# Second norm's scale and shift moved from VectorE into a third TensorE product per tile, for node rows and the second edge pass

**Trace summary.** How to read it: one execution, slowest core, us unless ns; L and a number is a source line. 1 busy time by engine, 2 the same in 40 slices (tenths; PEclk the granted TensorE clock), 3 DMA queues, 4 the chain that set the end, 5 groups by cost and what they waited for, 6 DMA issues and landing times.

```text
span 2698.4 us, 49663 instructions
## 1 busy us (share of the span) xinstructions
PE 1927.9 (71%) x9351; PEld 1616.7 (60%) x9351; DVE 2405.2 (89%) x10909; ACT 1960.5 (73%) x6192; POOL 1234.0 (46%) x1489
## 2 busy tenths in 40 slices
PE   3777588877887777676666666666777777589895
PEld 2776456555555555565555555556666666477674
DVE  6999889999999999899999999998999999666664
ACT  2888578888888888766666666667777777477775
POOL 0000176666666664044434434422565562066665
PEclk9878689999999999555555555555555555598987
DMA  5222133343434343233333333332555553266663
GB/s 167 87 89 92 37 97 108 113 122 113 124 111 125 113 120 107 83 112 122 122 119 121 122 121 116 122 98 87 163 153 157 158 154 108 79 166 163 164 159 90
DMA packets 413091, 322.48 MB, mean 120 GB/s; under 512 B 270482, under 2 KB 400301, under 8 KB 412801
## 3 DMA queue, kind: packets, MB, share of 16 engines
q1 hardware_dynamic: 381365, 288.58, 35.0%
q0 software_dynamic: 31584, 32.51, 5.7%
HBM read 182.14 MB, written 161.66 MB: 127 GB/s over the span
## 4 chain that ended last, share of the span: by engine, by line
DVE 33%; ACT 28%; PE 27%; issue 9%; DMA 1%; SPq 1%; DVEq 0%; POOL 0%; ACTq 0%; POOLq 0%
PE q L1028 14%; DVE bn_all L1450 7%; PE tp L1023 7%; ACT node_a L877 5%; ACT node_u L898 4%; ACT node_h L884 3%; ACT ut L872 3%; PE tp L1115 3%; DVE sums L1609 3%; DVE node_x L1559 2%; ACT edge_h L884 2%; ACT edge_a L877 2%; DVE edge_x L1559 2%; DVE e_u L1795 2%; PE q L1162 2%
## 5 line engine op out<-in xcount | busy, mean ns | idle before, releaser
L1028 PE MATMUL q<-w,ut 97*128 97x96 f32 x2354 | 457.5, 356 | 169.5 <-ACT ut L872 130.3
L872 ACT COPY ut<-tp 97x512 f32<-97x512 f32 (+1 forms) x590 | 336.8, 598 | 292.9 <-PE tp L1023 291.6
L1028 PEld LDWEIGHTS q<-w,ut 97*128 97x128 f32 x2354 | 399.8, 257 | 224.2 <-ACT ut L872 177.9
L1023 PE MATMUL tp<-ident,node_u 128*97 128x128 f32 x784 | 188.8, 383 | 421.9 <-ACT node_u L898 299.2
L877 ACT ACTIVATE node_a<-q,rstd_all 128x96 f32<-128x96 f32 x1568 | 395.4, 347 | 94.9 <-PE q L1028 94.2
L1023 PEld LDWEIGHTS tp<-ident,node_u 128*97 128x97 f32 x784 | 140.5, 233 | 480.8 <-ACT node_u L898 341.8
L1028 PE MATMUL q<-w1n,ut 97*128 97x96 f32 x1960 | 373.3, 355 | 1.8 <-ACT ut L872 1.8
L1028 PEld LDWEIGHTS q<-w1n,ut 97*128 97x128 f32 x1960 | 352.4, 269 | 3.1 <-ACT ut L872 3.1
L671 POOL DMA_INDIRECT zs<-z_dst,ixr x196 | 255.2, 1302 | 136.5 <-DMA zs<-z_src 69.3
L884 ACT ACTIVATE node_h<-node_x,node_nb,rstd_all 128x96 f32<-128x96 f32 x784 | 303.6, 468 | 6.8 <-DVE node_nb L1509 6.8
L671 POOL DMA_INDIRECT edge_x<-in_x_dram,ixr x196 | 256.9, 1311 | 89.2 <-issue 68.2
(11 more groups left out here) (287 smaller groups left out, 4554.4 us busy)
## 6 DMA issues: line engine op xcount, KB each, us to landing
node_x<-in_x_dram SPq DMA_DIRECT2D x196, 192.0 KB
out_dram<-node_o SPq DMA_DIRECT2D x196, 192.0 KB, 2.0
sum_tab<-sums SPq DMA_DIRECT2D x98, 192.0 KB, 1.9
hs<-h_src SPq DMA_DIRECT2D x98, 192.0 KB, 3.2
xd<-src_rows SPq DMA_DIRECT2D x25, 512.0 KB, 3.5
z_src<-edge_a SPq DMA_DIRECT2D x49, 196.0 KB, 2.6
z_dst<-ad SPq DMA_DIRECT2D x49, 196.0 KB, 2.7
zs<-z_src SPq DMA_DIRECT2D x49, 196.0 KB, 2.5
```

Of the source, the lines that this page charges most:

```text
L872: nc.scalar.copy(ut[0:n, k, :], TPS[k][0:n, :]).then_inc(ready.sem, 1)
L1023: i = pe.transpose(TPS[k][0:n, g * P:(g + 1) * P], rows[:, g, :], ident[:, :])
L1028: i = pe.matmul(qv(k, g), ut[0:w.shape[0], k, g * P:(g + 1) * P], w[:, :], start=True, stop=True)
```

**Old kernel.**

| What | Value |
|---|---|
| median of 3 runs | 2698.74 us |
| profiled execution, its own time | 2700.19 us |
| its span | 2698.4 us |
| VectorE (DVE) busy | 2405.2 us, 89% |
| ScalarE (ACT) busy | 1960.5 us, 73% |
| TensorE (PE) busy | 1927.9 us, 71% |
| mean granted TensorE clock | 0.713 |
| L1543 scale by g1, node rows, x784 | 245.2 us, 313 ns each |
| L1559 residual, node rows, x784 | 208.7 us, 313 ns each |
| L1532 shift by be1, node rows, from 1500 to 1800 us | 553 ns each, one per step |
| L872 copy of a transposed unit out of PSUM | 598 ns each |

**Task.**

```
h = relu(layernorm(x))
x = x + two layers of: tanh(segment_sum(norm * (h @ W)[src]) + b), then LN(.) * g + be
h = relu(layernorm(x))
x = x + gated edge messages averaged by target
```

**Modification.**

`a2` gets one more column, the standard deviation. TensorE transposes `a2` and multiplies it with a new matrix `w1z`, which holds the centring, `g1` and `be1`. VectorE then takes the product from PSUM, multiplies by the reciprocal deviation and adds the row of `x`, in one instruction per group of 128. The separate scaling and shift are dropped. The row of `x` is loaded a second time, straight into `x1`, as nothing copies it there any more. ScalarE copies one more transposed unit per step. For node rows the first and second product now share a PSUM bank (`product(0, ...)` twice), and their third uses the other. The second edge pass gets the same treatment, and four unused products per step; the first pass keeps five, and other steps have none. The node pipeline is one step longer.

```diff
-END = NU + 6
+END = NU + 7
+            dve.scalar_tensor_tensor(out=w1z[0:D, :], in0=ident[0:D, 0:D], scalar=-1.0 / D, in1=g1b[0:D, :],
+                                     op0=ALU.add, op1=ALU.mult)
...
+            def load_residual(u):
+                if u.within(NU):
+                    if (u - R).exists:
+                        sp.wait_ge(node.s_o.sem, node.s_o.upto(u - R))
+                    sp.dma_start(node.x1[:, u.slot], node_rows(x, u)).then_inc(node.x1_in[u.slot], 16)
...
# ScalarE, per step
-                if c is node and (t - 5).within(n):
...
-                    relu_x1(c, 0, G, t - 5, t)
+                if c is node and (t - 4).within(n):
+                    copy_ut(0, DA, c.s_tp3, c.s_ut3, t - 4, 4)
                 if t.within(n):
...
                     tanh(c.a1[:, t.slot, :, 0:D], k, c.rstd[0][:, w, 0:G], c.s_q1, c.s_a1, t)
+                if c is node and (t - 6).within(n):
...
+                    relu_x1(c, 0, G, t - 6, t)
...
-                    tanh(c.a2[:, (t - 2).slot], k + 1, c.rstd[1][:, w, 0:G], c.s_q2, c.s_a2, t - 2)
+                    tanh(c.a2[:, (t - 2).slot], 0 if c is node else k + 1, c.rstd[1][:, w, 0:G], c.s_q2, c.s_a2, t - 2)
...
# TensorE, per step
+            def node_chain(t):
+                c, n, a1, a2 = node, NU, t - 2, t - 4
+                if t.within(n):
+                    pe.wait_ge(c.s_relu.sem, c.s_relu.upto(t))
+                    pe.wait_ge(c.s_u.sem, c.s_u.upto(t))
+                    turn(c.u[:, t.c % 2], 0, DA, c.s_tp1)
+                if a1.within(n):
+                    pe.wait_ge(c.s_a1_std.sem, c.s_a1_std.upto(a1))
+                    turn(c.a1[:, a1.slot, :, 0:DA], 1, DA, c.s_tp2)
+                if t.within(n):
+                    pe.wait_ge(c.s_ut1.sem, c.s_ut1.upto(t))
+                if a2.within(n):
+                    pe.wait_ge(c.s_a2_std.sem, c.s_a2_std.upto(a2))
...
+                    turn(c.a2[:, a2.slot], 0, DA, c.s_tp3)
+                if t.within(n):
...
+                    product(0, w0, c.s_q1)
+                if a2.within(n):
+                    pe.wait_ge(c.s_ut3.sem, c.s_ut3.upto(a2))
+                    if (a2 - 1).exists:
+                        pe.wait_ge(c.s_x1.sem, c.s_x1.upto(a2 - 1))
+                    product(1, w1z, c.s_q3, of=4)
+                if a1.within(n):
+                    pe.wait_ge(c.s_ut2.sem, c.s_ut2.upto(a1))
+                    if t.within(n):
+                        pe.wait_ge(c.s_a1.sem, c.s_a1.upto(t))
...
+                    product(0, w1n, c.s_q2, of=1)
...
                 if (s - S1).within(EU):
-                    busy(s)
-                chain(node, 0, s, NU)
+                    busy(s, 5)
+                elif (s - S2).within(EU):
+                    busy(s, 4)
+                node_chain(s)
...
+                if k.within(EU + 1):
+                    pe.wait_ge(e2.s_a2_std.sem, e2.s_a2_std.upto(k))
+                    turn(e2.a2[:, k.slot, :, 0:DA], 3, DA, e2.s_tp3, mk)
...
+                    product(3, w1z, e2.s_q3, mk)
...
# VectorE
                 for g in range(G):
-                    series(s, 1 + g)
-                    if beside:
-                        scaled(node, u, 1, G, w, g)
-                series(s, 5)
-                if (s - 2).within(NU):
-                    add_be1(node, s - 2)
+                    series(s, 2 + g)
+                    if rows:
+                        if g == 0:
+                            dve.wait_ge(node.x1_in[u.slot], node.x1_in.upto(u))
+                            dve.wait_ge(node.s_q3.sem, node.s_q3.upto(u))
+                        i = product_row(node, u, 1, 1, g)
...
+                    if held and g < G - 1:
+                        hold_link(k, G - 2 - g)
                 series(s, 6)
...
+            def product_row(c, u, q, b, g):
+
+                o = G if c is node else 0
+                return dve.scalar_tensor_tensor(out=c.x1[:, u.slot, g, :], in0=qv(q, g),
+                                                scalar=c.rstd[b][:, u.c % 2, o + g:o + g + 1], in1=c.x1[:, u.slot, g, :],
+                                                op0=ALU.mult, op1=ALU.add)
```

More of the change, by code:

```diff
@@ L211, in build @@
         w1e = sb("w1e", [DZ, D])
+        w1z = sb("w1z", [DA, D])
         wa = sb("wa", [P, 2 * D])
@@ L270, in __init__ @@
             def __init__(self, name, step0, columns, sets):
-                self.x = ring(name + "_x") if name != "e2" else edge.x
+                self.x = ring(name + "_x") if name != "e2" else None
                 self.u = ring(name + "_u", DA if name != "e2" else DZ, 2)
                 self.a1 = ring(name + "_a1", DZ) if name != "e2" else None
-                self.a2 = ring(name + "_a2", D) if name != "e2" else edge.a1[:, :, :, 0:D]
+                self.a2 = ring(name + "_a2", DA if name == "node" else D) if name != "e2" else edge.a1
                 self.x1 = ring(name + "_x1") if name != "e2" else edge.x1
@@ L283, in __init__ @@
                 self.nb = sb(name + "_nb", [P, 2, G])
-                self.z = sb(name + "_z", [P, G, D])
+                self.z = sb(name + "_z", [P, G, D]) if name == "edge" else None
                 self.loaded = (ring_sems(name + "_loaded") if name != "e2"
@@ L293, in __init__ @@
                 self.s_h = sem(name + "_h") if name != "e2" else s_rowin.again(1)
-                self.s_z = sem(name + "_z") if name != "e2" else s_cntin.again(1)
+                self.s_z = None if name == "node" else sem(name + "_z") if name != "e2" else s_cntin.again(1)
                 self.s_tp1, self.s_ut1, self.s_q1 = (sem(f"{name}_{k}") for k in ("tp1", "ut1", "q1"))
@@ L300, in __init__ @@
                     self.s_relu = sem(name + "_relu")
-                self.s_xb = sem(name + "_xb") if name != "e2" else s_falls.again(1)
+                self.s_xb = None if name == "node" else sem(name + "_xb") if name != "e2" else s_falls.again(1)
+                if name == "node":
+                    self.x1_in = ring_sems("node_x1_in")
+                    self.s_a2_std, self.s_tp3, self.s_ut3, self.s_q3 = (
+                        sem(f"node_{k}") for k in ("a2_std", "tp3", "ut3", "q3"))
+                if name == "e2":
+                    self.s_a2_std, self.s_tp3, self.s_ut3, self.s_q3 = (
+                        k.again(EU) for k in (edge.s_a1_std, edge.s_tp2, edge.s_ut2, edge.s_q2))
                 if name != "edge":
@@ L337, in build @@
         hd3, sums3 = xd, sums
-        eg3, ab3, ex3, ln3 = node.z, node.h[:, 0], edge.z, node.h[:, 1]
+        eg3, ab3, ex3, ln3 = edge.u[:, 0, :, 0:D], node.h[:, 0], edge.z, node.h[:, 1]
         firsts, masked, masked2 = (msg[:, :, :].rearrange("p g d -> p (g d)")[:, k * P:(k + 1) * P]
@@ L419, in build @@
         in3_loaded = hd_stored.again((0, EU + 1, 16))
-        sum3_stored = sum_stored.again((0, EU, 16))
+        sum3_stored = rows_in.again((0, EU, 16))
         s_ix3, s_ixput3 = s_ix1.again(EU), s_now.again(2 * SEARCH)
         s_tp3, s_ut3, s_q3 = (c.again(EU) for c in (edge.s_tp1, edge.s_ut1, edge.s_q1))
-        s_tanh3, s_abs3, s_ea3, s_ln3 = (c.again(EU) for c in (edge.s_a1, edge.s_ut2, edge.s_a2, edge.s_h))
+        s_tanh3, s_ea3, s_ln3 = (c.again(EU) for c in (edge.s_a1, edge.s_a2, edge.s_h))
+        s_abs3 = e2.s_ut3.again(EU + 1)
         s_m3, s_gt3 = s_msg.again(EU), edge.s_x1.again(EU)
@@ L550, in load2, with load_residual2 @@
                     sp.dma_start(zd2[:, u.slot, 0:n, :], edge_rows(z_dst, u)).then_inc(zd2_loaded[u.slot], 16)
+            def load_residual2(u):
+                if u.within(EU + 1):
+                    n = 1 if u.j is None and u.c == EU else G
                     if (u - R).exists:
-                        sp.wait_ge(e2.s_xb.sem, e2.s_xb.upto(u - R))
-                    sp.dma_start(e2.x[:, u.slot, 0:n, :], edge_rows(x_dst, u)).then_inc(e2.loaded[u.slot], 16)
+                        sp.wait_ge(e2.s_o.sem, e2.s_o.upto(u - R))
+                    sp.dma_start(e2.x1[:, u.slot, 0:n, :], edge_rows(x_dst, u)).then_inc(e2.loaded[u.slot], 16)
             def load_overlay(u):
@@ L868, in _, with copy_ut @@
         def _(act):
-            def copy_ut(k, n, before, ready, u):
+            def copy_ut(k, n, before, ready, u, to=None):
                 act.wait_ge(before.sem, before.upto(u))
-                nc.scalar.copy(ut[0:n, k, :], TPS[k][0:n, :]).then_inc(ready.sem, 1)
+                nc.scalar.copy(ut[0:n, k if to is None else to, :], TPS[k][0:n, :]).then_inc(ready.sem, 1)
             def tanh(to, k, scale, before, ready, u, n=G):
@@ L926, in chain @@
                     tanh(c.a1[:, t.slot, :, 0:D], k, c.rstd[0][:, w, 0:G], c.s_q1, c.s_a1, t)
+                if c is node and (t - 6).within(n):
+                    if (t - 8).exists:
+                        act.wait_ge(c.s_o.sem, c.s_o.upto(t - 8))
+                    relu_x1(c, 0, G, t - 6, t)
                 if (t - 2).within(n):
-                    if (t - 2 - R).exists:
```

(122 more changed lines are left out.)

64 lines of the change are left out of this document (20 added, 44 removed).

**Forecast.** VectorE looked like the bound, but after step 141 a TensorE and ScalarE loop was as long. Losses of 157, 30, 7 and 25 us less a 64 us gain were summed to +155 us; forecast 2845 us, range 2610 to 2890.

**Outcome.** New time over old: 1.0675, so slower.

The changed kernel is slower: median 2884.30 us of 4 runs (2881.21 to 2887.28) against 2701.38 us of 4 runs before, a ratio of 1.0675 with a 95% interval of 1.0653 to 1.0698. The profiled execution has a span of 2880.4 us, 182.0 us more than before.

A forecast was written before the change was run, and what follows sets the result against it.

The forecast's parts named there:

- The tail: Node steps after the second edge pass: about 57 steps at 2.75 us were to lose 157 us.
- a ring of TensorE's work, second tanh and next relu: After step 141: 5.57 us TensorE work, 2.75 us added, 2.23 us waiting for ScalarE, making 10.55 us a step.
- The strongest way to the other side: After step 141 longer bursts lift the clock, loop 6.5 us, time about 2580 us; chance of faster overall 0.27.
- The second edge pass: Unused products lift the clock from 0.50 towards 0.96, so VectorE's relief counts: 1.3 us on 49 steps, -64 us.
- VectorE's relief: Work VectorE loses: four rows, about 1.0 us, and a shift, about 0.5 us; some 1.3 us a step.
- The first edge pass: ScalarE and TensorE run in turn with hardly any slack; copy and product add perhaps 0.5 us a step, +25 us.
- The sum: All terms over the whole kernel, stated as +155 us; the time predicted was 2845 us.
- the drain steps behind the two edge passes: Drain steps after both edge passes were to lose about 30 us.
- the extra step: The one step added to the node pipeline was to lose 7 us.

**Why the prediction was right in the outcome, and where its steps were off.**

The forecast was 2845 us, slower, in a range of 2610 to 2890; measured were 2884.3 us, 6 us inside its upper end. The main cause of the loss is the third set of four transposes and four products for each unit of node rows, put into a ring of TensorE and ScalarE that already set the step: after the second edge pass a step grew from 7.80 to 10.33 us, and that stretch lost 152.3 of the 182.0 us. With the node rows' part left out and the second edge pass's part kept, the kernel took 2669.7 us, 1.1% less than before; with both it is 6.7% more. A second ring, made by moving ScalarE's relu behind the first tanh, closed last in the changed kernel; with that ring cut the kernel still took 2874.2 us and the step 10.25 us, so the third set is enough by itself. No run had the third set without the other edits for the node rows.

- **The tail.** The prediction said that after the second edge pass a ring of TensorE's work, second tanh and next relu sets the step, and that it grows from 7.80 to 10.55 us. The step measured 10.33 us. The sizes were right: with one VectorE addition moved out of the way this ring stood bare, 8.08 us of TensorE (5.57 before the change) and 2.17 us of ScalarE, 10.25 us, at a granted clock of 0.50 as before the change. In the changed kernel itself the clock was 0.66 and this ring took only about 8.8 us; another ring set the step there. So the mechanism is borne out, but that the forecast step came so near to the measured one is in part luck.
- **What it missed there** is the second ring, which set the step of the changed kernel. ScalarE's relu of the finished rows was moved behind the first tanh, and VectorE's `node_o`, the addition that needs that relu, stands at the head of the series from which the next deviation comes. VectorE waited 3.84 us in a step at that place. In the trace of the changed kernel this was the ring that closed last. Taking away this ring alone, by moving the addition to a later place, gave 10 us: the clock fell to 0.50 and the first ring grew to the same length. Lifting the clock to 1.00 with three unused products a step, and nothing else, gave 96 us; `node_o` then held the step at 8.77 us, and the tail was still 66.7 us longer than before the change. Both together, with one store also put later in SyncE's order, gave 166 us, to 2718.4 us, with the tail down to 512.8 us from 671.6 (519.3 before the change). Where a second ring closes as soon as the first is cut, both must be cut. The Trainium skill's page "Perfetto Trace Analysis" (Per-engine timelines) describes VectorE and ScalarE as strict first-in, first-out engines. The trace agrees: the series' next instruction behind `node_o` had had its operand since 2112.0 us and started only at 2116.35, behind `node_o`.
- **The strongest way to the other side** was that longer bursts lift the clock in the tail and so make the time about 2580 us. The clock did rise part of the way, to 0.66, and the step was no shorter than at 0.50 (10.33 for 10.25 us), because the ring through `node_o` held it. Even at a clock of 1.00 the step was 8.77 us with that ring in place, more than the 7.80 before.
- **The second edge pass.** A gain of 64 us was predicted, 1.3 us a step; 55.8 were measured, 1.14 us a step. (The prediction itself had put VectorE's relief in this pass at twice 1.3 us, and then counted it once.) The reason given, that the clock is lifted and VectorE's relief then counts, needs splitting. With that pass's part alone 30.4 us were gained with the unused products and 29.5 without them, at clocks of 0.86 and 0.52: that is VectorE's relief, and the clock is worth nothing to it. The other 25 us came with the node rows' part, and only there do the unused products matter: without them the changed kernel took 84 us more. The Trainium skill's page "TensorE: Matmul & The Clock Gate" (Part 1) says that the throttled clock is the default and that activity releases it. The runs agree: the same pass showed 0.99 with the unused products and 0.64 without.
- **The first edge pass** was put at +25 us and measured +47.2. The term was mis-sized: an addition of 0.5 us a step was assumed, and it was about 1.0 us on average. The lines below show TensorE in one step of it, first before and then after: from the node rows' first transpose to the edge rows' it is 5.79 us instead of 3.95, as the new transposes wait for ScalarE's copy and the new product follows them. The later part gives back 0.57, so this step grows from 14.84 to 16.11 us.

```profile
900.02 0.60 PE L1023 MATMUL tp<-ident,node_u 128*97 128x128 f32 x4
...
903.97 0.60 PE L1023 MATMUL tp<-ident,edge_u 128*97 128x128 f32 x4
...
910.54 4.49 PE L1115 MATMUL tp<-ut,ident 97*128 97x512 f32 x10
...
914.86 0.60 PE L1023 MATMUL tp<-ident,node_u 128*97 128x128 f32 x4
```

```profile
909.92 0.60 PE L1048 MATMUL tp<-ident,node_u 128*97 128x128 f32 x4
...
912.01 0.68 PE L1048 MATMUL tp<-ident,node_a 128*97 128x128 f32 x4 [1.05 <-ACT ut L894]
...
913.39 1.10 PE L1053 MATMUL q<-w1z,ut 97*128 97x96 f32 x8
...
915.71 0.60 PE L1048 MATMUL tp<-ident,edge_u 128*97 128x128 f32 x4
...
921.71 4.48 PE L1171 MATMUL tp<-ut,ident 97*128 97x512 f32 x10
...
926.03 0.60 PE L1048 MATMUL tp<-ident,node_u 128*97 128x128 f32 x4
```

- **The search** before the first pass, left out of the sum, lost 22.4 us. VectorE waited there for the same relu, but with `node_o` moved the stretch was no shorter (361.0 for 358.5 us). The chain of waits tells more: between 90 and 280 us it ran mostly through VectorE before, which was busy for 188.0 of these 190 us; after the change VectorE was busy for 149.4 us, and the chain ran through TensorE (44%) and ScalarE (52%). So a ring of these two probably set the steps here as well, but no run tested it. The first pass's loss too is read from the two traces only; no run cut it by itself.
- **The sum.** Its terms add up to +155 us, that is 2854 us; the 2845 us lies 9 us lower, and no reason is given. The stretches gained and lost 182.4 us together. The tail, the drain steps behind the two edge passes and the extra step were put at 194 us, and the tail and the stretch between the passes lost 168.6; the first pass lost 22 us more than its term, the search 22.4 that had none, and the second pass won 8 us less. These errors partly cancel, so the nearness of the sum is in part luck too.

**What to carry to other kernels.**

Work that is moved off the busiest engine pays only where that engine alone sets the step; here VectorE was 97% busy in the second pass and in the tail, yet in the tail a ring of TensorE and ScalarE was just as long (7.80 us a step), and the moved work landed in it. Before moving work, follow one step from an instruction to its next turn in every ring that crosses engines, and ask what each ring becomes. When a second ring is as long, or grows to that length once the first is cut, an experiment that cuts only one can show almost nothing: 10 us here, where both cuts gave 166. Unused products bought time only where TensorE was in the longest ring: in the second edge pass they were worth 84 us with the node rows' third product, and nothing without it.

**What was not expected of the hardware.**

In the tail the clock was higher where TensorE was busy for less of the time, at nearly the same work (871 and 883 matmuls in 250 us). With TensorE busy for 153.5 of 250 us and idle for 3.6 us ahead of each step's first transpose the granted clock was 0.66; with the VectorE addition `node_o` moved to a later place it was busy for 197.9 of 250 us, idle for 2.2 us at that place, and the clock was 0.50. In the first case the clock rose within the step: in the step shown, eight transposes took 2.05 us, just as they did in the run at 0.50, and the last two products 1.06 and 1.10 us, where the run at 0.50 took 1.91 and 1.92. Why it rose in the one and not in the other is not shown. The busy time itself grows as the clock falls, so a busy share read at the low clock does not tell which clock a stretch will get; the granted clock has to be read from the run.
